# Up-projections as plain fp32 matmuls on 64-row halves of the array, one per image, in a vision tower kernel

**Trace summary.** The page is one execution under the profiler, slowest core; times in us unless marked ns, Lnnn a source line. Parts: engine busy times, 40 slices in busy tenths (PEclk is TensorE's granted clock), DMA queues, the critical chain, the costliest instruction groups (busy, mean ns, idle before and its releaser), DMA issues.

```text
span 929.1 us, 20237 instructions; the slowest of 8 cores (924.9 to 929.1 us)
## 1 busy us (share of the span) xinstructions
PE 850.8 (92%) x7587; PEld 527.9 (57%) x7587; DVE 680.6 (73%) x1259; ACT 596.6 (64%) x1188; POOL 387.3 (42%) x464
## 2 busy tenths in 40 slices
PE   6989999989899999889899988989998998789995
PEld 3446666645466666555575575557556654555562
DVE  4558888888588888886678759667966887485562
ACT  1465766676666666666677677667676667456562
POOL 2077787830778788403060043006003400155664
PEclk9989999999999999999999999999999999799998
DMA  3240000000000000000000000000000000355662
GB/s 76 27 155 2 2 2 2 2 2 1 1 3 2 2 3 2 2 0 22 26 2 1 1 1 1 1 1 2 1 1 1 1 1 1 65 125 102 127 159 64
DMA packets 28181, 23.08 MB, mean 25 GB/s; under 512 B 18021, under 2 KB 26853, under 8 KB 27926
## 3 DMA queue, kind: packets, MB, share of 16 engines
q1 hardware_dynamic: 27694, 21.70, 10.4%
q10 hardware_dynamic: 392, 0.09, 0.0%
HBM read 19.82 MB, written 1.81 MB: 23 GB/s over the span
## 4 chain that ended last, share of the span: by engine, by line
PE 69%; DVE 18%; ACT 5%; issue 3%; POOL 3%; DMA 0%; POOLq 0%; DVEq 0%; ACTq 0%; SPq 0%
PE bank L733 10%; PE bank L432 7%; PE bank L309 6%; PE bank L741 5%; PE bank L310 5%; PE bank L229 4%; PE bank L797 4%; PE bank L1638 4%; DVE XN L269 3%; PE bank L1201 3%; PE bank L1115 2%; PE bank L1212 2%; PE bank L780 2%; PE bank L802 2%; PE bank L1190 2%
## 5 line engine op out<-in xcount | busy, mean ns | idle before, releaser
L928 POOL TENSOR_TENSOR ssb<-ssb,smax 128x392 f32<-128x392 f32 x128 | 107.8, 842 | 56.3 <-DVE smax L887 56.3
L816 ACT ACTIVATE prob<-ssb 128x392 f32<-128x392 f32 x128 | 69.0, 539 | 93.9 <-POOL ssb L928 91.8
L733 PE MATMUL bank<-kbd,qbd 128*128 128x392 f32 x256 | 120.0, 554 | 3.0 <-issue 3.0
L923 POOL TENSOR_TENSOR kbd<-ksb,headmask 128x392 f32<-128x392 f32 x128 | 108.3, 847 | 0.9 <-ACT ksb L857 0.9
L248 ACT ACTIVATE rs<-bank,rows 128x396 f32<-128x396 f32 (+1 forms) x128 | 74.2, 590 | 53.0 <-PE bank L229 49.7
L229 PE MATMUL bank<-KS,spread 128*128 128x396 f32 (+1 forms) x240 | 99.1, 538 | 8.0 <-ACT KS L242 2.8
L1292 POOL TENSOR_TENSOR qs<-raw,qm 99x512 f32<-99x512 f32 x16 | 17.2, 1075 | 213.5 <-DVE qm L1262 213.5
L901 DVE RECIPROCAL rcp<-bank 128x196 f32<-128x196 f32 x64 | 88.3, 1380 | 17.6 <-PE bank L802 17.1
L741 PEld LDWEIGHTS bank<-ident,prob 128*128 128x128 f32 x512 | 63.4, 141 | 40.9 <-issue 23.0
L1696 ACT ACTIVATE hid<-bank,mv 128x396 f32<-128x396 f32 x128 | 65.4, 593 | 33.1 <-PE bank L310 32.6
L450 ACT ACTIVATE hid<-bank,lv 128x396 f32<-128x396 f32 x128 | 64.6, 595 | 28.5 <-PE bank L310 28.4
(11 more groups left out here) (222 smaller groups left out, 1860.6 us busy)
## 6 DMA issues: line engine op xcount, KB each, us to landing
KS<-moe_weights SPq DMA_DIRECT2D x128, 99.0 KB, 3.5
lw<-in_lin_w SPq DMA_DIRECT2D x4, 512.0 KB, 10.2
pos<-in_positions SPq DMA_DIRECT2D x1, 1584.0 KB, 10.3
out<-raw SPq DMA_DIRECT2D x14, 99.0 KB
tw<-in_tok_w SPq DMA_DIRECT2D x2, 512.0 KB, 4.8
rel<-in_rpb_rev SPq DMA_DIRECT2D x49, 3.1 KB, 2.5
mw<-in_moe_w SPq DMA_DIRECT2D x1, 520.0 KB
w1f<-in_moe_w SPq DMA_DIRECT2D x1, 512.0 KB
```

Source lines behind the costliest of these rows:

```text
L733: pe.matmul(banks[1 + i % 2][:, 0:HEADS * WIN], qbd[:, (i // NW) % 2, i % NW, :], kbd[:, i % 4, :, :], start=True, stop=True).then_inc(sa[ ...
L923: pool.tensor_tensor(kbd[:, g % 4, :, :], k.unsqueeze(1).broadcast_to([P, HEADS, WIN]), headmask[:, :].unsqueeze(2).broadcast_to([P, HEADS ...
L928: pool.tensor_tensor(ssb[:, i % 3, :, :], ssb[:, i % 3, :, :], smax[:, i % 3, :].unsqueeze(2).broadcast_to([P, HEADS, WIN]), ALU.subtract) ...
```

**Old kernel.**

| what | before |
|---|---|
| time, median of 3 runs | 930.97 us |
| profiled execution: its time, its span | 931.15 us, 929.1 us |
| span of the 8 cores | 924.9 to 929.1 us |
| granted TensorE clock, mean of a core | 0.976 to 0.980 |
| PE busy | 850.8 us, 92% |
| DVE busy | 680.6 us, 73% |
| ACT busy | 596.6 us, 64% |
| POOL busy | 387.3 us, 42% |
| chain that ended last | PE 69%, DVE 18%, ACT 5%, issue 3%, POOL 3% |

**Computes.**

```python
# windowed-attention blocks, 2 times: x is 56*56 tokens of 64 channels an image
y = _layernorm(x, p['n2g'], p['n2b'])
y = jax.nn.gelu(y @ p['w1'].T + p['b1'], approximate=False)   # 64 -> 256
x = x + y @ p['w2'].T + p['b2']                               # 256 -> 64
# linear-attention layers, 4 times, on 3137 tokens: W1 (64, 256), W2 (256, 64)
# experts: 8 of them, W1 (8, 64, 128), W2 (8, 128, 64), two chosen for each token
```

**Change tried.** The split tiles and `split_chunk`, `exact`, `split_weights` and `early_splits` are gone. The up-projections read the normalised chunk as it is, in plain fp32: for each half of the hidden units (or each expert) one matmul on rows 0 to 63 for image 0 and one on rows 64 to 127 for image 1, one right behind the other, into two banks. The order of the four results, and so of the gelus, goes from image by image to half by half. TensorE waits for the normalised chunk itself (`s_xn`), and for both banks of a pair ahead of its first matmul.

```diff
--- before.py
+++ after.py
@@ -109,9 +109,8 @@
         rs = sb("rs", [P, RS, CW])
         hid = sb("hid", [P, 8, CW])
 
-        xs = sb("xs", [P, 2, 2, CW], F32R)
-        w1p = sb("w1p", [P, 2 + LAYERS, 2, FF], F32R)
-        w1e = sb("w1e", [P, 2, EXP * P], F32R)
+        w1p = sb("w1p", [P, 2 + LAYERS, FF])
+        w1e = sb("w1e", [P, EXP * P])
...
@@ -284,39 +283,7 @@
-        s_hi = sem("split_high")
-        s_lo = sem("split_low")
-
-        def split_chunk(dve, it, k, width, used):
-
-
-
-            used()
-            x = XN[:, k * width:(k + 1) * width]
-            for h in range(2):
-                r0, r1 = h * C, (h + 1) * C
-                last = dve.tensor_copy(xs[r0:r1, k % 2, h, 0:width], x[r0:r1, :])
-            last.then_inc(s_hi, 1)
-            dve.wait_ge(s_hi, it * CH + k + 1)
-            for h in range(2):
-                r0, r1 = h * C, (h + 1) * C
-                o = xs[C - r0:2 * C - r0, k % 2, h, 0:width]
-                last = dve.tensor_tensor(o, x[r0:r1, :], xs[r0:r1, k % 2, h, 0:width].bitcast(F32), ALU.subtract)
-            last.then_inc(s_lo, 1)
-
-        def exact(pe, out, wh, wl, moving):
-
-            pe.matmul(out, wh, moving, start=True, stop=False)
-            return pe.matmul(out, wl, moving, start=False, stop=True)
-
-        s_w1h = sem("w1_high")
-        s_w1l = sem("w1_low")
-
-        def split_weights(dve, n, w):
-
-            dve.tensor_copy(w1p[:, n, 0, :], w).then_inc(s_w1h, 1)
-            dve.wait_ge(s_w1h, n + 1)
-            dve.tensor_tensor(w1p[:, n, 1, :], w, w1p[:, n, 0, :].bitcast(F32), ALU.subtract).then_inc(s_w1l, 1)
+        s_w1 = sem("w1_stored")
...
         s_dn = sem("ff_down")
         s_fr = sem("ff_residual")
 
-        def early_splits(it, width, norms, also=None, at=(CH - 5, CH - 3)):
-
-            def early(dve, k):
-                if also:
-                    also(dve, k)
-                if k in at:
-                    n = at.index(k)
-                    dve.wait_ge(s_xn, norms * CH + n + 1)
-                    split_chunk(dve, it, n, width, lambda: None)
-            return early
...
@@ -411,17 +367,18 @@
             def _(pe):
                 def up(k):
                     if k == 0:
-                        pe.wait_ge(s_w1l, it + 1)
-                    pe.wait_ge(s_lo, done(1, k))
-                    for u in range(4):
-                        n = 4 * k + u
-                        if n >= len(UP_BANKS):
-                            pe.wait_ge(s_ge, done(4, n - len(UP_BANKS)))
-                        elif n == shared:
+                        pe.wait_ge(s_w1, it + 1)
+                    pe.wait_ge(s_xn, norms * CH + k + 1)
+                    for j in range(2):
+                        n = 4 * k + 2 * j
+                        if n + 1 >= len(UP_BANKS):
+                            pe.wait_ge(s_ge, done(4, n + 1 - len(UP_BANKS)))
+                        elif n <= shared <= n + 1:
                             pe.wait_ge(s_rs, norms * CH + CH)
-                        h, j = divmod(u, 2)
-                        exact(pe, up_bank(n)[:, 0:width], w1p[:, it, 0, j * P:(j + 1) * P],
-                              w1p[:, it, 1, j * P:(j + 1) * P], xs[:, k % 2, h, 0:width]).then_inc(s_up, 1)
+                        for h in range(2):
+                            r = slice(h * C, (h + 1) * C)
+                            pe.matmul(up_bank(n + h)[:, 0:width], w1p[r, it, j * P:(j + 1) * P],
+                                      XN[r, k * width:(k + 1) * width], start=True, stop=True).then_inc(s_up, 1)
 
                 def down(k):
                     pe.wait_ge(s_ge, done(4, 4 * k + 3))
@@ -430,7 +387,7 @@
                     for j in range(2):
                         for h in range(2):
                             last = pe.matmul(banks[4 + k % 2][h * C:(h + 1) * C, 0:width],
-                                             w2[:, j * C:(j + 1) * C], hid[:, 4 * (k % 2) + 2 * h + j, 0:width],
+                                             w2[:, j * C:(j + 1) * C], hid[:, 4 * (k % 2) + 2 * j + h, 0:width],
                                              start=(j == 0), stop=(j == 1))
...
@@ -448,19 +405,11 @@
                         if k >= 2 and u == 0:
                             act.wait_ge(s_dn, done(1, k - 2))
                         act.activation(hid[:, 4 * (k % 2) + u, 0:width], up_bank(4 * k + u)[:, 0:width], ACT.Gelu,
-                                       bias=f1[:, u % 2:u % 2 + 1]).then_inc(s_ge, 1)
+                                       bias=f1[:, u // 2:u // 2 + 1]).then_inc(s_ge, 1)
 
             @block.vector
             def _(dve):
-                def used(k):
-                    if k >= 2:
-                        dve.wait_ge(s_up, done(4, 4 * (k - 2) + 3))
-
                 for k in range(CH + 1):
-                    if 1 <= k < CH - 1:
-                        if k == 1:
-                            dve.wait_ge(s_xn, norms * CH + CH)
-                        split_chunk(dve, it, k + 1, width, lambda: used(k + 1))
                     if k:
                         dve.wait_ge(s_dn, done(1, k - 1))
                         x = cols((k - 1) * width, width)
...
@@ -994,7 +943,7 @@
                 swin_attention(block, it, base, shift, norms)
                 layer_norm(block, norms + 1, STRIP, lambda k: xcols(base + k * STRIP, STRIP),
                            lambda k, r: [(strip(k), xcols(base + k * STRIP, STRIP), r)],
-                           ready=strip_added, early=early_splits(it, STRIP, norms + 1), dve_squares=LN2_DVE,
+                           ready=strip_added, dve_squares=LN2_DVE,
                            squares_given=True, act_given=LN2_ACT, variances_given=len(LN2_DVE),
                            var_banks=LN2_BANKS, preload=False)
                 feed_forward(block, it, STRIP, lambda a, n: xcols(base + a, n),
...
@@ -1384,10 +1333,7 @@
                 dve.wait_ge(s_fm, part + 1)
                 if part < 2:
                     w = slice(part * HALF_UP, (part + 1) * HALF_UP)
-                    dve.tensor_copy(w1e[:, 0, w], banks[2][:, 0:HALF_UP]).then_inc(s_w1h, 1)
-                    dve.wait_ge(s_w1h, 2 + LAYERS + part + 1)
-                    dve.tensor_tensor(w1e[:, 1, w], banks[2][:, 0:HALF_UP], w1e[:, 0, w].bitcast(F32), ALU.subtract)\
-                        .then_inc(s_w1l, 1)
+                    dve.tensor_copy(w1e[:, w], banks[2][:, 0:HALF_UP]).then_inc(s_w1, 1)
                     return
                 dve.tensor_copy(mw[:, MW["r"]:MW["r"] + U], banks[2][:, 0:U])
                 dve.tensor_copy(mv[:, MV["b2"]:MV["b2"] + EXP], banks[2][:, U:U + EXP])
...
@@ -1621,13 +1567,14 @@
                         k, u = divmod(i, U)
                         e, h = divmod(u, 2)
                         if u == 0:
-                            pe.wait_ge(s_lo, (2 + LAYERS) * CH + k + 1)
+                            pe.wait_ge(s_xn, (7 + 2 * LAYERS) * CH + k + 1)
                         if i == 2:
                             pe.wait_ge(s_rs, 16 * CH)
-                        if i >= 4:
-                            pe.wait_ge(sm["gelu"], i - 3)
-                        exact(pe, banks[UP[i % 4]][:, 0:CW], w1e[:, 0, e * P:(e + 1) * P],
-                              w1e[:, 1, e * P:(e + 1) * P], xs[:, k % 2, h, :]).then_inc(sm["up"], 1)
+                        if h == 0 and i >= 4:
+                            pe.wait_ge(sm["gelu"], i - 2)
+                        r = slice(h * C, (h + 1) * C)
+                        pe.matmul(banks[UP[i % 4]][:, 0:CW], w1e[r, e * P:(e + 1) * P], XN[r, k * CW:(k + 1) * CW],
+                                  start=True, stop=True).then_inc(sm["up"], 1)
 
                     def down(m):
                         e = m % EXP
@@ -1704,10 +1651,6 @@
                     weigh(dve, 0)
                     for m in range(MIXES):
                         k, e = divmod(m, EXP)
-                        if m == 0:
-                            split_chunk(dve, 2 + LAYERS, 1, CW, lambda: None)
-                        if e == 2 and 1 <= k < CH - 1:
-                            split_chunk(dve, 2 + LAYERS, k + 1, CW, lambda: dve.wait_ge(sm["up"], U * k))
                         if m == 3:
                             pick_first(dve, 1)
                         if m == 6:
```

More of the change, by code:

```diff
@@ L351, in fold_products @@
                 pe.wait_ge(s_fb, PAIR_FREE[n])
-                pe.wait_ge(s_w1l, PAIR_FREE[n])
+                pe.wait_ge(s_w1, PAIR_FREE[n])
             pe.wait_ge(s_fg, 2 * n + 1)
@@ L369, in fold_stored, with fold_w1 @@
             act.activation(w[:, TW["p"]:TW["p"] + out_cols], ba[:, 3 * P:3 * P + out_cols], ACT.Copy).then_inc(s_fs, 1)
-        def fold_split(dve, n, w, out_v):
+        def fold_w1(dve, n, w, out_v):
             bb = banks[PAIRS[n] + 1]
@@ L376, in fold_split @@
             dve.tensor_copy(out_v, bb[:, FF + P:FF + P + 2]).then_inc(s_fb, 1)
-            split_weights(dve, n, bb[:, 0:FF])
```

(15 more changed lines are left out.)

**Outcome.** The kernel now needs 1.6% less time.

The changed kernel takes 915.94 us (median of 4 runs) against 930.48 us before: the ratio is 0.9843, 95% interval 0.9826 to 0.9860, so 14.5 us or 1.6% faster.

The account below looks back on a forecast made before the run. The prediction took TensorE to set the pace once a feed-forward runs, unchanged at 3.13 us a chunk; 10 us from six feed-forward starts and 2.5 us from the experts gave 931 - 12.5 = 918.5 us, range 906 to 935.

Parts of the forecast that it names:

- only a small part of VectorE's 104 us of splitting was on the path: VectorE's 112 casts and 112 subtractions: 104 us go, but TensorE stood idle for them only 12.7 us, at six feed-forward starts.
- the start is then limited by the gelus: Feed-forward start: gelus at 0.52 us each let the third chunk start near 582.2 instead of 583.50.
- The forecast of 10 us for six starts: Starts of the six feed-forwards: 1.3 us saved in four and 2.5 us in the other two, 10 us.
- The 2.5 us of the two windowed blocks: Starts of the other two feed-forwards: an estimated 2.5 us saved in each, within the 10 us.
- the two row halves overlap as the two column halves do: TensorE up-projection: if so, four plain fp32 matmuls cost 4 x 0.37 = 1.48 us against 1.65.
- The forecast's price for no overlap: 48 chunks and 32 expert groups: 1.48 us more each, 118 us, ending at 1037 us; slower in all 0.20.
- The step that counted the gain in pace as nothing: Steady chunk pace on TensorE: 0.17 us less a chunk, counted as nothing, so the pace of 3.13 us stays.
- eight weight loads still had to fit in: TensorE up-projection: reason for counting the 0.17 us as nothing; passes paced by loads, 0.2 us a chunk, would end near 935.
- The step that expected 2.5 us from two splits leaving VectorE at the start of the experts: Experts' start, where VectorE also does the routing: two splits of 1.85 us leave it, 2.5 us saved.
- The sum, 12.5 us: Whole kernel: 10 us from feed-forward starts and 2.5 us from the experts, 931 to 918.5 us; faster 0.74.

**Why the prediction was right, and the two steps that missed.**

The main cause of the 14.5 us (930.48 to 915.94) is that TensorE no longer waits for VectorE's split of the first chunks at the start of each of the six feed-forwards. With the splitting put back and the new matmuls kept, the kernel took 926.16 us, so the activation splits cost 10.2 us, and those of the experts, put back alone, cost nothing (916.24 us). With the old matmuls kept and nearly all splits taken out it took 922.03 us, 8.4 us below the kernel before. The second cause is a shorter up-projection on TensorE, worth 4.3 us with the splits in place.

- That only a small part of VectorE's 104 us of splitting was on the path: right. VectorE is 108.5 us less busy and the kernel 14.5 us shorter. With the splits put back, TensorE waits 1.34 us for them at the second chunk and 0.61 us at the third chunk of a linear layer's feed-forward and never after it, as each later split ends inside the three microseconds of the chunk before.
- That the start is then limited by the gelus: right. From the first gelu to the third chunk's up-projection the time went from 4.91 to 3.57 us, 1.3 us as forecast, and TensorE's waits there now name ScalarE. The forecast of 10 us for six starts (1.3 us in four, 2.5 in two) compares well with the 10.2 us that the splits cost when put back. The 2.5 us of the two windowed blocks had been derived from no row, and from the first gelu to the third chunk 1.8 and 1.7 us were gained there, so 8.9 us in all on core 0. With the work ahead of the first gelu counted as well, the six starts are 12.5 us shorter on that core; where those 3.6 us come from isn't shown.
- That the two row halves overlap as the two column halves do: right, and the forecast hung on it. With all up-projections on rows 0 to 63, everything else the same, the kernel took 1022.67 us. The forecast's price for no overlap was 118 us more, 1.48 us a chunk or expert group; measured are 1.33 us a chunk and 107 us, of which some 95 at an unchanged clock, as the slowest core's granted clock was 0.970 in that run. The Trainium skill, "TensorEngine Tiling (Array Packing)", section Key Properties, says "Tiles operate independently"; these runs agree, with 1.53 us for four matmuls on two halves and 2.86 on one.
- **The step that counted the gain in pace as nothing missed.** The forecast had worked out 0.17 us less a chunk and struck it out, as eight weight loads still had to fit in. Measured are 0.12 us: the up-projection went from 1.65 to 1.53 us and a chunk from 3.13 to 3.01 or 3.02 us, which makes 2.9 us in the steady part of the six feed-forwards. The loads of 64 rows by 128 columns, 187 ns each in the records, did not pace the passes, which followed each other at 333 ns on each half.
- **The step that expected 2.5 us from two splits leaving VectorE at the start of the experts missed.** With the splits put back in the experts alone the kernel took 916.24 us against 915.94, no difference. Nobody waited for these splits, and VectorE itself sat 12.7 us waiting for the expert weights to come back by DMA in the changed kernel (13.6 before). TensorE's pace in the experts did fall, to 3.02 us a group from 3.12 where it runs steadily, but little of it is seen in the time: from the last feed-forward's end to the kernel's end the median of the eight cores is 158.6 us before and 158.0 after, with over 4 us between the cores in each. What takes up the rest of the 32 groups' 0.1 us each isn't shown.

The sum, 12.5 us, came out only 2 us short partly by luck: the 2.5 us forecast for the experts' splits, which gave nothing, stand against 2.9 us of pace in the feed-forwards that it left out.

**What to carry to other kernels.**

Work that is taken off a busy engine pays only where its consumer waited, and a table of waits by consumer shows that: before the change TensorE stood idle 12.7 us for the splits, and that, not their 104 us of busy time, was near the 10.2 us which they cost. In this kernel a high/low split in two fp32r passes over 128 stacked rows had no edge over plain fp32 (1.65 against 1.53 us for four up-projections), as the contraction is 64 long and a second one of the same size is at hand for the other row half; with all of them on one half, plain fp32 took 1022.67 us here in place of 915.94. Where both halves have work, put neighbours on different halves, above all where a wait can part them: with both matmuls of one image first and then both of the other the kernel took 918.33 us (one run), 2.4 us more.

**What the runs showed of the hardware.**

- A plain fp32 pass of 396 columns starts 0.333 us behind the one before on its row half, with 64 or with 128 rows; a matmul is two passes. An fp32r pass over 128 rows and as many columns starts 0.18 us behind the one before. So four fp32 matmuls on two halves (1.53 us with the first pass's 0.1 us extra) beat eight fp32r passes (1.65 us).
- TensorE overlaps the row halves even if two matmuls of one half stand ahead of two of the other: the eight passes still started two by two and the up-projection took 1.53 us. The third matmul's weight load, known by the wait that it carries, started 0.014 us behind the first one's. The semaphore counts still came in program order: the trace has one count at 577.24 us and the other three at 577.90 to 577.99, where the alternating order has two at once (573.22 and 573.26). So the second gelu started 0.67 us behind the first and not at 0.5 us. The Trainium skill, "TensorE: Matmul & The Clock Gate", section The mechanism, says that matmuls start and end in program order; the counts fit that, the starts differ from it here, and the measurement decides.
- The first pass of an up-projection took 0.10 us longer to be followed than the later ones (0.44 against 0.333 us), with the halves alternating, on one half and over all 128 rows. The section Key Properties of "TensorEngine Tiling (Array Packing)" in the Trainium skill says that a change of tiling mode drains TensorE; the 0.10 us fits that, but no run isolates it, and it was as large before the change, when the switch was from 128 by 64 to the whole array (0.29 against 0.18 us).
